# Attention scores: a step's natural pairs ahead of their masks, another order of pieces, and 32-column weights in the weighing

## The edit

In each step the natural scores of both pairs are issued first, and the masks of both pairs after them. The pieces of natural scores 0 to 3 come in the order of query tiles 0, 1, 2, 3 (widths 128 to 512) in place of 3, 2, 1, 0, so that a step's natural and transposed widths add up more evenly; the width of a piece is computed from the piece. In the weighing the weights per head are 32 columns instead of 17: the 15 further columns are those of the next head, with zeros behind the last one. What they produce lands in PSUM rows that nothing uses.

```diff
+VALUES = NT * H * (HD + 1)
...
 def piece(s):
 
-    if s < 4:
-        return 3 - s, 0
     if s < 8:
         return s, 0
     return 15 - s, 1
+
+
+def piece_width(s):
+    i, kc = piece(s)
+    return min(BANK, P * (i + 1) - BANK * kc)
...
-        v = sb("v", [P, B, NT, H, HD + 1])
+        v_all = sb("v_all", [P, B, VALUES + 2 * HD])
+        v = v_all[:, :, 0:VALUES].rearrange("p b (t h e) -> p b t h e", h=H, e=HD + 1)
...
-            nc.gpsimd.memset(v[:, 0:2, :, :, HD:HD + 1], 1.0).then_inc(v_set, 1)
+            for b in range(2):
+                nc.gpsimd.memset(v[:, b, :, :, HD:HD + 1], 1.0)
+                nc.gpsimd.memset(v_all[:, b, VALUES:], 0.0).then_inc(v_set, 1)
...
-                nc.vector.tensor_reduce(top[:, n % 2, kc, :, a * NT + i], ps[:, dve_bank(job):dve_bank(job) + 2, 0:width(s)],
+                nc.vector.tensor_reduce(top[:, n % 2, kc, :, a * NT + i], ps[:, dve_bank(job):dve_bank(job) + 2, 0:piece_width(s)],
...
-            def natural_scores(p, a):
-
-                job = ("nat", p, a)
+            def natural_scores(p):
+
                 n, s = p // NS, p % NS
                 i, kc = piece(s)
-                slot, w, bank = n % SLOTS, width(s), dve_bank(job)
-                if p == 0 and a == 0:
+                slot, w = n % SLOTS, piece_width(s)
+                if p == 0:
                     pe.wait_ge(masks_set, 3)
-                if s == 0 and a == 0:
+                if s == 0:
                     pe.wait_ge(ops_loaded[slot], N_OPS * (n // SLOTS + 1))
-                dve_slot_free(job)
-                for h in range(2):
-                    rows = slice(64 * h, 64 * h + ROWS)
-                    last = nc.tensor.matmul(ps[:, bank + h, 0:w], op_q[rows, slot, a, i * P:(i + 1) * P],
-                                            op_k[rows, slot, a, kc * BANK:kc * BANK + w], start=True, stop=not DIAG[s])
+                for a in range(PAIRS):
+                    bank = dve_bank(("nat", p, a))
+                    dve_slot_free(("nat", p, a))
+                    for h in range(2):
+                        rows = slice(64 * h, 64 * h + ROWS)
+                        last = nc.tensor.matmul(ps[:, bank + h, 0:w], op_q[rows, slot, a, i * P:(i + 1) * P],
+                                                op_k[rows, slot, a, kc * BANK:kc * BANK + w], start=True, stop=not DIAG[s])
+                    if not DIAG[s]:
+                        last.then_inc(dve_full, 1)
                 if DIAG[s]:
-                    for h in range(2):
-                        last = nc.tensor.matmul(ps[:, bank + h, w - P:w], ident_b[:], causal[:], start=False, stop=True)
-                last.then_inc(dve_full, 1)
+                    for a in range(PAIRS):
+                        bank = dve_bank(("nat", p, a))
+                        for h in range(2):
+                            last = nc.tensor.matmul(ps[:, bank + h, w - P:w], ident_b[:], causal[:], start=False, stop=True)
+                        last.then_inc(dve_full, 1)
...
                 for h in range(GH):
-                    last = nc.tensor.matmul(ps[32 * h:32 * h + HD + 1, PV_BANK, o:o + w],
-                                            v[:, n // G, j, (n % G) * GH + h, :], probs[:, t % PB, h, 0:w],
+                    at = (j * H + (n % G) * GH + h) * (HD + 1)
+                    last = nc.tensor.matmul(ps[32 * h:32 * h + 2 * HD, PV_BANK, o:o + w],
+                                            v_all[:, n // G, at:at + 2 * HD], probs[:, t % PB, h, 0:w],
                                             start=(j == 0), stop=(o + P == BANK))
...
                 if t + LEAD < NSTEP:
-                    natural_scores(t + LEAD, 0)
-                    natural_scores(t + LEAD, 1)
+                    natural_scores(t + LEAD)
```

More of the change, by code:

```diff
@@ L239, in stage_a @@
         h_ts = (out_t[:], probs[:, 0].rearrange("p (f c) n -> p f (c n)", f=2))
-        wmod = v[:, 2:4].rearrange("p b t h e -> p (b t h e)")[:, 0:2 * 6 * E].rearrange("p (k n) -> p k n", k=2)
+        wmod = v_all[:, 2:4].rearrange("p b n -> p (b n)")[:, 0:2 * 6 * E].rearrange("p (k n) -> p k n", k=2)
         mod_row = probs[0:B, 0].rearrange("p h n -> p (h n)")
@@ L399, in _ @@
             pool.wait_ge(dve_full, DVE_NO["modr", 2] + 1)
-            nc.gpsimd.memset(v[:, 2:4, :, :, HD:HD + 1], 1.0).then_inc(v_set, 1)
+            for b in range(2, 4):
+                nc.gpsimd.memset(v[:, b, :, :, HD:HD + 1], 1.0)
+                nc.gpsimd.memset(v_all[:, b, VALUES:], 0.0).then_inc(v_set, 1)
             for b in range(B):
@@ L881, in weigh_values @@
                         pe.wait_ge(pv_set, 1)
-                        pe.wait_ge(v_set, 2)
+                        pe.wait_ge(v_set, 4)
                     if s == 0 and n % G == 0:
@@ L939, in _ @@
                     values(*job[1:])
-                if job[0] == "nat":
-                    natural_scores(*job[1:])
+                if job[0] == "nat" and job[2] == 0:
+                    natural_scores(job[1])
                 if job[0] == "tmax":
```

## What the kernel has to compute

```python
q = _gelu(jnp.concatenate([q_c, q_r], axis=-1)).reshape(b, s, H, HD).transpose(0, 2, 1, 3)
k = _gelu(jnp.concatenate([k_c, k_r], axis=-1)).reshape(b, s, H, HD).transpose(0, 2, 1, 3)
scores = jnp.einsum('bhqd,bhkd->bhqk', q, k) * scale
causal = jnp.triu(jnp.ones((s, s), dtype=bool), k=1)
scores = jnp.where(causal[None, None], -jnp.inf, scores)
attn = jax.nn.softmax(scores, axis=-1)
out = jnp.einsum('bhqk,bhkd->bhqd', attn, v)
...
x = x + ga * attention(h)
...
x = x + gb * experts(h)
```

## The kernel as it stood

| | |
|---|---|
| median of 3 runs | 1302.22 us |
| the profiled execution's own time | 1299.16 us |
| its span | 1297.2 us |
| TensorE matmul busy | 1127.8 us (87%) |
| VectorE busy | 726.5 us (56%) |
| ScalarE busy | 487.1 us (38%) |
| natural scores, L836 | x768, 440 ns each |
| masks of natural scores, L840 | x512, 231 ns each |
| weighing, L887 | x1536, 514 ns each |
| 300 to 400 us: TensorE / VectorE / ScalarE busy | 97.70 / 64.52 / 58.58 us, granted clock 1.00 |
| 200 to 300 us: the same | 94.61 / 60.92 / 52.54 us, granted clock 0.77 |

### One profiled run, no edit

How to read it: one execution, slowest core, us unless ns; L and a number is a source line. 1 busy time by engine, 2 the same in 40 slices (tenths; PEclk the granted TensorE clock), 3 DMA queues, 4 the chain that set the end, 5 groups by cost and what they waited for, 6 DMA issues and landing times. The chain is left out here.

```text
span 1297.2 us, 18268 instructions
## 1 busy us (share of the span) xinstructions
PE 1127.8 (87%) x6796; PEld 651.9 (50%) x6796; DVE 726.5 (56%) x1156; ACT 487.1 (38%) x1013; POOL 347.9 (27%) x269
## 2 busy tenths in 40 slices
PE   5734978999999999999999998448998999999997
PEld 2312433343444444444444432226877877778786
DVE  5432676467766665666755650155655456564553
ACT  2113524566654665566555565100211211111110
POOL 1223531010000100110001000156553644544554
PEclk9677885799999999999999997857998999999999
DMA  6187522132234321243231000142203113031020
GB/s 225 65 162 171 186 83 81 25 66 45 51 66 96 53 42 30 48 98 51 51 67 51 2 2 1 56 131 99 90 26 114 65 49 114 0 114 74 25 99 17
DMA packets 54475, 93.63 MB, mean 72 GB/s; under 512 B 6820, under 2 KB 38180, under 8 KB 53380
## 3 DMA queue, kind: packets, MB, share of 16 engines
q1 hardware_dynamic: 51908, 90.90, 26.2%
q10 hardware_dynamic: 2496, 1.78, 0.4%
HBM read 66.70 MB, written 25.30 MB: 71 GB/s over the span
## 5 line engine op out<-in xcount | busy, mean ns | idle before, releaser
L641 DVE TENSOR_REDUCE top<-ps_attn 128x2 f32<-128x1024 f32 (+3 forms) x384 | 352.8, 955 | 161.1 <-PE ps_attn L840 117.5
L519 ACT ACTIVATE probs<-ps_attn 128x512 f32<-128x512 f32 (+3 forms) x768 | 336.9, 490 | 249.2 <-PE ps_attn L868 192.8
L1407 PE MATMUL ps_ffn<-h_parts,w_in 128*128 128x512 f32 x960 | 244.5, 405 | 4.6 <-DVE hidden L1299 4.4
L1407 PEld LDWEIGHTS ps_ffn<-h_parts,w_in 128*128 128x128 f32 x960 | 181.1, 195 | 45.1 <-DVE hidden L1299 5.9
L864 PE MATMUL ps_attn<-op_q,op_k 50*128 50x512 f32 (+3 forms) x768 | 172.3, 445 | 21.2 <-ACT probs L519 16.7
L836 PE MATMUL ps_attn<-op_k,op_q 48*128 48x512 f32 (+3 forms) x768 | 162.8, 440 | 13.5 <-DVE top L641 5.1
L887 PE MATMUL ps_attn<-probs,v 128*17 128x512 f32 (+3 forms) x1536 | 169.3, 514 | 0.0
L1191 ACT ACTIVATE act_g<-ps_ffn 128x512 f32<-128x512 f32 x80 | 47.8, 598 | 321.8 <-PE ps_ffn L1407 321.8
L1407 PE MATMUL ps_ffn<-w_out,hid_parts 128*128 128x256 f32 x960 | 140.2, 300 | 7.8 <-POOL hid_parts L1139 7.8
L426 POOL TENSOR_TENSOR x<-x,proj 128x512 f32<-128x512 f32 x16 | 20.3, 1272 | 467.4 <-DVE proj L688 467.4
L864 PEld LDWEIGHTS ps_attn<-op_q,op_k 50*128 50x128 f32 x768 | 74.3, 190 | 141.5 <-ACT probs L519 99.5
(11 more groups left out here) (132 smaller groups left out, 857.0 us busy)
## 6 DMA issues: line engine op xcount, KB each, us to landing
qk_parts<-parts SPq DMA_DIRECT2D x32, 512.0 KB, 2.8
share<-combine_d SPq DMA_DIRECT2D x8, 2048.0 KB, 7.1
op_k<-qk_parts SPq DMA_DIRECT2D x96, 128.0 KB, 4.4
op_q<-qk_parts SPq DMA_DIRECT2D x96, 128.0 KB, 4.6
x<-in_x SPq DMA_DIRECT2D x6, 1024.0 KB, 7.0
x<-x SPq DMA_DIRECT2D x8, 512.0 KB, 3.4
x_b<-x SPq DMA_DIRECT2D x8, 512.0 KB, 5.5
res<-x SPq DMA_DIRECT2D x8, 512.0 KB, 4.8
```

The costliest lines, as they stand in the source:

```text
L519: nc.scalar.activation(probs[:, t % PB, h, 0:w], ps[:, act_bank(job), 0:w], ACT.Exp, scale=float(HD) ** -0.5).then_inc(act_done, 1)
L641: nc.vector.tensor_reduce(top[:, n % 2, kc, :, a * NT + i], ps[:, dve_bank(job):dve_bank(job) + 2, 0:width(s)], AX.X, ALU.max).then_inc(dv ...
L1407: last = nc.tensor.matmul(dst, stationary(a), moving(c), start=start and k == 0, stop=stop and k == 2, skip_group_check=True)
```

## A guess before measuring

The prediction took TensorE's own sequence to bound the kernel from about 220 to 820 us. Grouping saved 17 us, even widths 1, wider weights cost 3: 1302 - 17 - 1 + 3 = 1287 us, range 1273 to 1303.

## Timing with the edit

The kernel now needs 1.6% more time.

The kernel with the change took 1329.67 us, the median of 10 runs (1313.39 to 1351.38), beside 1300.56 us for the kernel before (10 runs, 1294.4 to 1308.18). The ratio is 1.0163 with a 95% interval of 1.0117 to 1.0209: slower by 1 to 2%, where a gain was forecast. That ratio leaves out each kernel's runs over 1.5% above its own fastest, so it lies under the ratio of the medians (1329.67 / 1300.56 = 1.022). The profiled execution took 1331.88 us, with a span of 1329.9 us (before 1297.2).

What follows compares the result with a forecast made beforehand.

Steps and rivals of the forecast that it cites:

- What bounds the kernel: Attention, about 220 to 820 us: TensorE bounds it; in 400 us its wait for the exponentials adds up to only 5.3 us.
- What grouping saves: Masked steps: grouping pairs and masks saves 0.09 + 0.10 = 0.19 us each; 128 steps, at most 24 us.
- What grouping loses beside unmasked scores: 512- and 384-wide steps after four full ones lose the gain, beside unmasked exponentials half goes; 5.5 of 8 steps count, 17 us.
- The wider weights: Weighing: 32-column weights stream as many columns of data, their 95 ns loads overlap; cost 0 to 6 us, 3 likely.
- The order of the pieces: Pieces 0 to 3: evening the widths balances engines that TensorE hardly waits for; gain 0 to 2 us.
- The way to the other side: Eight wider loads in the open per weighing cost 19 us, VectorE's later start loses most grouping: 1315 us; slower by over 1%: 0.07.

## Afterwards

### Why the prediction was wrong

**The main cause.** The change made the kernel slower because the masks of both pairs of natural scores (queries x keys, which VectorE reduces to row maxima) now stand behind both pairs. That makes TensorE and VectorE wait for each other in the wide masked pieces that follow fully unmasked ones (8 and 9 of the 12): TensorE once per group of heads, in piece 9, for up to 0.6 us. Behind about half of these waits TensorE's clock fell to half, and that cost far more than the waits. Experiments on the order of the masks show it. With the masks together in pieces 0 to 3 only the kernel took 1292.6 us (0.998 of the time before), with them together in pieces 8 to 11 only 1352.7 us (1.0375), with the whole change 1329.7 us (1.0163), against 1300 to 1302 us before; with the grouping alone, in the old order and with 17 columns, 1347.6 us (1.026, from two runs). From 300 to 750 us the granted clock was 1.00 before and with only pieces 0 to 3 grouped, 0.92 with the whole change and 0.91 with only pieces 8 to 11 grouped.

That the waits make the clock fall is read from the traces; no kernel had such a wait without the grouping. The profiles of the four kernels that have the wait show 46 of them from 300 to 750 us, and 26 were followed by half clock within 5 us. Only two falls, at 705 us with the whole change and at 561 us with pieces 8 to 11 grouped, have none of them in the 30 us before. The four kernels without the wait had no half clock in this stretch at all. Why 20 of the 46 waits were followed by none, and why a stretch at half clock lasts 3 us in one place and 41 us in another, stays open.

**What bounds the kernel: right.** The forecast said that TensorE's own sequence bounds the attention, so that a change is worth what it takes off it. The spans of 1297.2 us before and of 1329.9 us after differ by 32.7 us, and the clock of TensorE alone accounts for about 36 us of loss in 450 us of the stage ((1 - 0.92) x 450).

**What grouping saves: right in kind, too small.** The forecast took 0.19 us off TensorE per masked step, from the start of one group of matmuls to the next. A 384-wide piece took 1.18 us ungrouped and 0.88 us grouped: 0.30 us. The masks gave 0.09 of it (0.42 to 0.33 us), about as forecast; the two pairs gave 0.21 (0.76 to 0.55 us), where it had put 0.09 on them. Over the four steps with pieces 0 to 3 (from the first transposed pair of one to that of the step behind them) it was 12.98 us ungrouped (619.75 to 632.73 us) and 11.94 us grouped (609.83 to 621.77 us), 1.04 us or 0.26 per piece; in 16 groups of heads 17 us.

**What grouping loses beside unmasked scores: seen, far too small.** The forecast named the mechanism, the first pair's masks behind a second pair that waits for a bank that VectorE still reads, and then only let it eat the gain of these steps. It does more. The four steps with pieces 8 to 11 took 11.59 us with each pair's masks behind it (595.33 to 606.92 us) and 12.18 us grouped (597.65 to 609.83 us), 0.59 us more, 9 us in 16 groups; nearly all of it is one step, 384 wide, of 1.08 us that became 1.59 us. It is a loop: the reduction of the first pair can't start before the second pair has its bank, the second pair's bank comes free when VectorE ends the step before, and VectorE then has nothing to do for 0.75 us. Up to here the change still gains, 16 x (1.04 - 0.59) = 7 us.

**The step that failed: the clock was taken as fixed.** The sum had no term for it, and it is the largest one: about 36 us lost in the middle of the attention. With some 3 us for the wider weights and the gain of 7 us that makes 32 us, beside the 32.7 us between the two profiled spans; the start and the end of the attention are not counted in it. The kernel before kept the full clock in the middle of the attention with TensorE busy for 439.41 of 450 us. After the change, 5 us with 3.94 us busy came before a fall to 0.50, and weighings that had held TensorE 1.00 us held it 1.86 us. The Trainium skill describes this in TensorE: Matmul & The Clock Gate, section "A second HAM failure mode: psum-queue depth-cycling": where the groups of matmuls go round through PSUM banks, frequent small idle times between them make the clock swing between its two levels. This case's trace agrees: the new idle times are waits for a PSUM bank, and the clock went from 1.00 to a mean of 0.92. The same section and the waits that the forecast itself had found would have been reason enough for a rival with a clock in it.

The executions of the changed kernel say the same without any experiment: the one with a mean clock of 0.897 had a span of 1311.4 us, one with 0.880 a span of 1329.9 us. Span times mean clock is 1176 and 1170 us, and 1297.2 x 0.910 = 1180 us before. As a rough measure (not all of the kernel goes with this clock), the changed kernel has a little less to do and is granted less to do it with.

**The wider weights: small alone, not settled together.** The forecast put 0 to 6 us on them. At the full clock a 512-wide weighing went from 0.98 us (432.54 to 433.52 us) to 1.00 us (611.94 to 612.94 us), some 3 us in 192 weighings. Alone they gave 1307.5 us with the clock full in the middle, a ratio of 1.0069 (1.0022 to 1.0117), so small, but likely more than those 3 us. In the whole change they go with 20 us by the medians (1329.7 us with 32 columns, 1309.4 us with 17) and some 12 us by the ratios (1.0163 beside 1.0067), and in the profiles with a lower clock from 300 to 750 us (0.92, and 0.95 with 17). Both profiles have twelve waits, and half clock behind six of them; the difference lies in one stretch of 41 us with 32 columns. A stretch as long stands in the profile of the grouping alone, with 17. So the profiles don't show that the wider weights bring more falls, and what they do beside the waits stays open.

**The order of the pieces: right.** The forecast gave it 0 to 2 us, since TensorE hardly waited for the engines that it balances. Alone it was worth nothing (ratio 1.0002, 0.996 to 1.0044).

**The way to the other side: it had the right parts and the wrong sum.** The forecast's strongest way to a slower kernel, 1315 us, was wider weight loads in the open and VectorE's later start. The second is the cause, not by eating the gain but through the clock. The loads in the open at 0.1 us per weighing would have been 19 us, or 1.5%; alone, the wider weights cost 0.2 to 1.2%. A slower kernel was given a chance of only 7%, although a new wait in an engine that had been nearly free of them had been read from the rows.

### What to carry to other kernels

Before you regroup the work of a bounding TensorE, follow the ring of PSUM banks: if the consumer's start is moved behind a second producer that waits for the same consumer, you have built a loop, and a two-slot ring has no slack for it. Group where the consumer has time to spare (here the pieces beside masked transposed scores, 0.26 us each) and leave the order alone where it has none. Treat a new wait of half a microsecond in a dense matmul stream as a risk to the clock (here about half of such waits were followed by half clock), and read the clock row before the busy times.

### What the runs showed of the hardware

- Once low, the clock can stay low although TensorE has no idle time left. In the kernel after it was busy for all of these 20 us, at half clock throughout:

```profile
440.00:460.00 20.00, 20.00 (x94) 7.46 (x92) 6.15 (x14) 6.88 (x16) 0.00 (x0) 0.50 0.01 2
```

- The cost of a wait is uneven. Within one profile the stretches at half clock lasted from 3 to 41 us, and half of the waits were followed by none. The changed kernel's times that its ratio counts went from 1313 to 1332 us, those of the one before from 1294 to 1308 us.
- Two pairs of matmuls on half the rows each, followed by four full-row masks, take 0.26 us per piece less than pair, masks, pair, masks on average, though the work is the same: so changing between the two kinds of matmul costs TensorE time of its own.
